# A mixture of experts in an attention block: experts' matmuls with stationary weights and 512 or 384 slots moving, weights streamed once for each group of slots, and the slot table made by matmuls

## The chip, the cores and the metric

One core of one Trainium2 chip. The time is the device time of one execution in microseconds (us), the median of several executions. The engines are PE (TensorE matmul; PEld is its weight load), DVE (VectorE), ACT (ScalarE), POOL (GpSimd) and SP (SyncE, which only issues DMAs here).

## What is computed

x is 4 x 1024 tokens of 512 features, in f32. It is layer-normalised, goes through causal attention with 16 query heads and 4 key/value heads, and the attention's result is multiplied by the silu of a mixture of experts on the same normalised rows:

```python
xn = _layernorm(x, axis=-1)
s = _L0_attn_ref(xn, Wq, Wk, Wv, Wo)
g = _silu(_L0_ffn_ref(xn, gate_w, w1, w2, w3))
x = x + s * g
```

In the mixture each token takes its 2 best of E = 8 experts (8192 token-expert pairs in all), and each expert is a gated MLP of width M = 1792:

```python
router_probs = jax.nn.softmax(x_flat @ gate_w, axis=-1)
topk_w, topk_idx = jax.lax.top_k(router_probs, TOP_K)
h = jax.lax.ragged_dot(x_rep_sort, w1, group_sizes)
h = jax.nn.silu(h) * jax.lax.ragged_dot(x_rep_sort, w3, group_sizes)
out_sort = jax.lax.ragged_dot(h, w2, group_sizes)
```

With the inputs of the reference the experts get 1058, 1011, 1002, 996, 1035, 1057, 1017 and 1016 pairs. In blocks of 128 slots that is 9, 8, 8, 8, 9, 9, 8 and 8, together 67 blocks.

## The kernel before, in words

The program has three stages, one after the other, each a block in which the five engines run their own instruction streams and meet on semaphores; the next stage starts when all engines have ended the one before.

**Route** (`stage_route`). 32 tiles of 128 tokens in 8 steps of 4: SP loads x (L170), DVE makes the statistics, POOL normalises (L246), SP stores the rows `xn` (L176), PE turns them (L325), ACT and DVE split the turned tiles into a high part (ACT's copy to fp32r, L284) and the rest (DVE's difference, L387), SP stores both (L182, L185) for the attention, and PE multiplies them with the router's weights (L336). Then DVE finds the two best experts, PE counts tokens by two matmuls (L344, L345), and DVE works out for each token its two slots, `posi` (L457). The table slot -> token is made by POOL with indirect DMAs to DRAM, one for each of 32 tiles and 2 choices (L265), in 8 rounds that each wait for the round before to land.

**Experts** (`stage_experts`). The MLP width is cut into two halves of 896. For each expert and each half, `passes` goes over the expert's blocks of 128 slots: 67 blocks, 134 passes. A pass of PE (`body`) is `up` for 448 columns of both up matrices (24 matmuls, stationary: the block's turned tokens, moving: 448 columns of weights), `turn_h` (7 transposes of the h of the pass before), `up` for the other 448 (24 matmuls), `turn_x` (4 transposes of the next block), and `down` for the pass before (21 matmuls with 512 columns of weights moving). Every product is three fp32r matmuls, high x high, high x low and low x high. ACT does the silu, DVE the product, and both split what PE has turned (L701, L771 for x; L709, L777 for h). The weights of the next half are loaded by SP in 12 pieces of 448 KB through a ring of 3 tiles (L571), and ACT and DVE split them (L587, L593) between their other work in the first two passes of a half. Weights are so loaded once: 8 experts x 11 MB. POOL gathers the block's rows by an indirect DMA (L611). The first half's output goes to DRAM, is fetched again and added (L714, L786).

**Attention** (`stage_attention`): loops of 8 query blocks over 16 rounds; it gathers each token's two expert rows (L1147). PE's inner loop there has 720 matmuls in its body, and a loop around it holds that body twice (L998, L999).

The slots of block b are rows 128 b and following of the experts' output. The change touches `Scratch`, `stage_route`, `stage_experts`, and in the attention only where the slots are read.

## Time and profile before

| | |
|---|---|
| three runs | 4750.17, 4755.15, 4755.33 us, median 4755.15 |
| the profiled execution's own time | 4765.52 us |
| its span, first to last instruction | 4763.6 us |
| PE busy | 4332.7 us, 91% of the span |
| DVE, ACT, POOL busy | 2182.9, 1684.8, 1090.5 us |
| mean granted clock of PE | 0.965 |
| moved by DMA | 318.74 MB, 67 GB/s over the span |

A busy time counts each instruction from its start to a modelled end, and matmuls overlap, so for PE the distance from one start to the next is what a matmul costs. Times in rows are counted from the start of the span. "Issue" in a row is idle time in which the engine waited for nothing that the profile shows. In rows of the order of instructions and of the profile the names are the program's tiles (e_ = experts, r_ = route, a_ = attention), output first.

### The profile page before, as it was taken

The numbers are of one execution on the slowest core, as the hardware profiler recorded it, in microseconds if no ns is written. First come the engines' busy times: TensorE is split into PE (matmuls) and PEld (weight loads), VectorE is DVE, ScalarE is ACT, GpSimd is POOL, SyncE is SP. The second block draws the span as 40 slices with busy tenths as digits, with TensorE's granted clock in tenths as the row PEclk, the third lists the DMA queues.
The fourth block names the chain that finished last, engine by engine and source line by source line (L and its number), as shares of the span: only waits on it lengthen the run. The fifth ranks groups of instructions, "written<-read, shape, count | busy, mean of one in ns | idle before, by whom it ended". The sixth has DMA issues, their size and how long they took to land. (4 is left out here: it accounts for less than half of the span.)

```text
span 4763.6 us, 68077 instructions
## 1 busy us (share of the span) xinstructions
PE 4332.7 (91%) x23141; PEld 3776.9 (79%) x23142; DVE 2182.9 (46%) x3786; ACT 1684.8 (35%) x3346; POOL 1090.5 (23%) x1568
## 2 busy tenths in 40 slices
PE   5029999999999999999978999999998999999997
PEld 4028888888888888888867888788887888788886
DVE  4131323333232223323225666666666666766666
ACT  2021222222222122222214444544455444554444
POOL 5320000000000000000003333333333333433333
PEclk8569999999999999999989999999999999999999
DMA  7231222222221222222231001210012000210002
GB/s 263 78 106 45 93 86 88 88 86 88 86 90 56 74 81 90 88 86 90 72 93 37 20 22 42 84 35 22 22 53 90 23 9 22 87 56 23 22 16 65
DMA packets 231456, 318.74 MB, mean 67 GB/s; under 512 B 16570, under 2 KB 130922, under 8 KB 231338
## 3 DMA queue, kind: packets, MB, share of 16 engines
q1 hardware_dynamic: 184138, 211.82, 14.1%
q0 software_dynamic: 17968, 52.22, 3.7%
q10 hardware_dynamic: 29232, 53.23, 3.2%
q8 instruction: 62, 1.02, 0.1%
q14 instruction: 56, 0.46, 0.0%
HBM read 241.30 MB, written 75.90 MB: 67 GB/s over the span
## 5 line engine op out<-in xcount | busy, mean ns | idle before, releaser
L641 PE MATMUL e_up<-e_up_hi,e_xth 128*128 128x448 f32 x2144 | 796.0, 371 | 15.0 <-DVE e_xtl L771 15.0
L641 PE MATMUL e_up<-e_up_hi,e_xtl 128*128 128x448 f32 x2144 | 783.8, 366 | 0.0
L641 PE MATMUL e_up<-e_up_lo,e_xth 128*128 128x448 f32 x2144 | 783.4, 365 | 0.0
L1112 POOL TENSOR_SCALAR a_prob<-a_prob,a_recip 128x896 f32<-128x896 f32 (+7 forms) x512 | 395.8, 785 | 959.0 <-DVE a_recip L1468 958.2
L1475 DVE TENSOR_TENSOR a_ptl<-a_ppt,a_pth 128x512 fp32r<-128x512 f32 x576 | 385.7, 686 | 319.9 <-ACT a_pth L1367 319.9
L1367 ACT ACTIVATE a_pth<-a_ppt 128x512 fp32r<-128x512 f32 x576 | 331.0, 596 | 515.4 <-PE a_ppt L1248 515.4
L611 POOL DMA_INDIRECT e_xg<-xn_rows,e_idx x135 | 133.1, 986 | 1583.6 <-PE e_px L632 1569.7
L777 DVE TENSOR_TENSOR e_htl<-e_ht,e_hth 128x512 fp32r<-128x512 f32 (+1 forms) x270 | 155.7, 618 | 731.0 <-ACT e_hth L709 731.0
L1357 ACT ACTIVATE a_prob<-a_ps,a_nmax 128x896 f32<-128x896 f32 (+7 forms) x512 | 379.2, 742 | 293.0 <-DVE a_nmax L1463 292.5
L641 PEld LDWEIGHTS e_up<-e_up_hi,e_xth 128*128 128x128 f32 x2144 | 404.0, 188 | 48.5 <-issue 14.8
L641 PEld LDWEIGHTS e_up<-e_up_lo,e_xth 128*128 128x128 f32 x2144 | 404.4, 189 | 31.7
L641 PEld LDWEIGHTS e_up<-e_up_hi,e_xtl 128*128 128x128 f32 x2144 | 403.6, 188 | 31.6
L658 PE MATMUL e_py<-e_down_hi,e_hth 128*128 128x512 f32 x945 | 383.5, 406 | 23.4 <-DVE e_htl L777 23.4
L1463 DVE TENSOR_REDUCE a_nmax<-a_ps 128x1 f32<-128x896 f32 (+7 forms) x512 | 375.2, 750 | 42.5 <-PE a_ps L1237 36.3
L658 PE MATMUL e_py<-e_down_hi,e_htl 128*128 128x512 f32 x945 | 372.3, 394 | 0.0
L658 PE MATMUL e_py<-e_down_lo,e_hth 128*128 128x512 f32 x945 | 372.2, 394 | 0.0
L1248 PE MATMUL a_ppt<-a_ident,a_prob 128*128 128x128 f32 x2304 | 329.6, 274 | 7.1 <-issue 5.4
L734 ACT ACTIVATE e_gate<-e_up 128x448 f32<-128x448 f32 x134 | 73.0, 545 | 724.6 <-PE e_up L641 696.0
L1234 PE MATMUL a_ps<-a_kth,a_qth 128*128 128x512 f32 (+3 forms) x768 | 282.2, 367 | 46.3 <-DVE a_ktl L1485 46.1
L798 DVE TENSOR_TENSOR e_h<-e_up,e_gate 128x448 f32<-128x448 f32 x268 | 165.7, 618 | 345.1 <-ACT e_gate L738 345.1
L1248 PEld LDWEIGHTS a_ppt<-a_ident,a_prob 128*128 128x128 f32 x2304 | 271.1, 141 | 55.2 <-issue 5.9
L1234 PE MATMUL a_ps<-a_ktl,a_qth 128*128 128x512 f32 (+3 forms) x768 | 268.2, 349 | 0.0
(202 smaller groups left out, 8659.1 us busy)
## 6 DMA issues: line engine op xcount, KB each, us to landing
e_ring<-in_L_ffn_w SPq DMA_DIRECT2D x204, 448.0 KB, 4.0
expert_out<-e_yo ACTq DMA_DIRECT2D x135, 256.0 KB, 2.0
e_y_first<-expert_out ACTq DMA_DIRECT2D x68, 256.0 KB, 2.7
a_raw<-in_L_attn_Wq SPq DMA_DIRECT2D x16, 1024.0 KB, 5.1
a_raw<-in_L_attn_Wo SPq DMA_DIRECT2D x16, 1024.0 KB, 5.1
r_xin<-in_L_attn_x SPq DMA_DIRECT2D x8, 1024.0 KB, 7.9
xn_rows<-r_xn SPq DMA_DIRECT2D x8, 1024.0 KB, 5.1
xt_hi<-r_xth SPq DMA_DIRECT2D x8, 1024.0 KB, 7.8
```

Of the source, the lines that this page charges most:

```text
L611: nc.gpsimd.indirect_dma_start(xg[:, :], None, sc.xn, bass.IndirectOffsetOnAxis(idx[:, 0:1], 0)).then_inc(gathered, 16)
L641: last = nc.tensor.matmul(p_up[c][w][:, 0:HN], xs[:, d, :], ws[buf][:, w, d, c * HN:(c + 1) * HN], start=(n == 0), stop=(n == 3 * DC - 1))
L658: last = nc.tensor.matmul(p_y[:, :], hs[:, m, :], ws[buf][:, m, :], start=(n == 0), stop=(n == 3 * MC - 1))
L777: nc.vector.tensor_tensor(htl[:, a:b, :], p_ht[i][:, 0:(b - a) * P].rearrange("p (m t) -> p m t", t=P), hth[:, a:b, :].bitcast(F32), ALU.s ...
L798: nc.vector.tensor_tensor(h[:, c * HN:(c + 1) * HN], p_up[c][1][:, 0:HN], gate[:, c * HN:(c + 1) * HN], ALU.mult).then_inc(h_ready, 1)
L1112: nc.gpsimd.tensor_scalar(a, a, recip[i % 2][:, h:h + 1], 1.0, ALU.mult, ALU.mult).then_inc(normed, 1)
L1234: last = nc.tensor.matmul(dst[:, a:b], q[:, h, :], k[:, a:b], start=(n == 0), stop=(n == 2 and not diagonal))
L1248: last = nc.tensor.transpose(p_pt[r % 2][:, h * P:(h + 1) * P], prob[i % 2][:, h, k * P:(k + 1) * P], ident[:, :])
L1357: nc.scalar.activation(prob[i % 2][:, h, 0:n], p_s[h % 2][:, 0:n], ACT.Exp, bias=nmax[i % 2][:, h:h + 1], accum_out=total[i % 2][:, h:h + ...
L1367: nc.scalar.activation(pth[n % 2][:, :], p_pt[r % 2][:, :], ACT.Copy).then_inc(p_hi, 1)
L1463: nc.vector.tensor_reduce(nmax[i % 2][:, h:h + 1], p_s[h % 2][:, 0:(i + 1) * P], AX_X, ALU.max, negate=True).then_inc(maxed, 1)
L1475: nc.vector.tensor_tensor(ptl[n % 2][:, :], p_pt[r % 2][:, :], pth[n % 2][:, :].bitcast(F32), ALU.subtract).then_inc(p_lo, 1)
```

## The change

- **Groups.** A block of work is now a group of 4 (WIDE) or 3 blocks of one expert. Route works out on DVE how many groups of 4 and of 3 each expert gets: 8 blocks are two 4s, 9 blocks three 3s. With the counts above these are 10 groups of 4 and 9 groups of 3, in this order, and no block is empty. The lists of experts and first rows stay in SBUF (`sc.group_expert`, `sc.group_row`), as the table of slots does (`sc.slots`).
- **Experts' matmuls.** `up(g, m, n)` makes 128 of the 1792 hidden features (m = 0 to 13) for all slots of the group: the weights are stationary, and the turned tokens move, 512 or 384 columns. h comes out with features on partitions, so it needs no turning; `down(g, m, blocks)` uses it as the stationary side, with 512 columns of w2 moving, and sums over all 14 m in one PSUM bank for each block. The order is up(0), up(1), down(0), up(2), down(1) ... up(13), down(12), turn of the next group, down(13).
- **Weights** are loaded for each group again: 7 chunks of 2 m, each with one 512 KB load for w1, w3 and w2, each into a single tile (`e_raw0` to `e_raw2`), and split into 7 places for the m. `split_plan` puts a chunk's split 4 m ahead of its use: ACT and DVE each split w1 and w3 (4 instructions of 128x512 on each of the two engines) behind the silu of an even m, and w2 (2 instructions on each) behind that of an odd m, ahead of the copy of h.
- **Output.** One store for each group; nothing is fetched and added. The zeros behind the last slot are now stored in the experts' stage (28 x 256 KB), behind the first six weight loads on SP.
- **Slot table.** DVE builds one-hot matrices of lane and block for 8 columns at a time, POOL multiplies the block's one by the token number, and PE sums 64 products in one PSUM bank; nothing of it goes to DRAM. Some 30 small DVE operations for the groups stand ahead of `posi`.
- **Route's stores.** The turned tiles have 8 buffers each, ACT and DVE no longer wait for their stores, and SP issues these 16 stores behind the last store of `xn`.

```diff
-HALVES = 2
-HM = MLP // HALVES
-MC = HM // P
-HN = HM // 2
-MIN_BLOCKS = 3
+MT = MLP // P
+WIDE = 4
+GROUPS = 31
+PAIRS = 2 * (EXPERTS + 1)
+SPARE_BLOCKS = 3
 FULL_BLOCKS = 2 * TOKENS // P
-BLOCKS = FULL_BLOCKS + MIN_BLOCKS * EXPERTS
...
+        self.slots = ctx.enter_context(nc.sbuf_tensor("slots", [P, BLOCKS + WIDE], I32))
+        self.groups = ctx.enter_context(nc.sbuf_tensor("groups", [1, 2], I32))
+        self.group_expert = ctx.enter_context(nc.sbuf_tensor("group_expert", [1, GROUPS + 1], I32))
+        self.group_row = ctx.enter_context(nc.sbuf_tensor("group_row", [1, GROUPS + 1], I32))
...
-        self.slot_token = nc.dram_tensor("slot_token", [SLOTS, 1], I32, kind="Internal").ap()
...
-        self.y = [nc.dram_tensor(f"expert_out{h}", [SLOTS + P, DM], F32, kind="Internal").ap()
-                  for h in range(HALVES)]
+        self.y = nc.dram_tensor("expert_out", [SLOTS + WIDE * P, DM], F32, kind="Internal").ap()
...
-            with sp.Fori(0, STEPS - 2) as g:
...
+            for g in range(STEPS):
                 store(g)
-                sp.wait_ge(x_loaded, 16 * (g + 2))
-                close_wait(sp, passed)
-                load(g + 2)
+                if g + 2 < STEPS:
+                    sp.wait_ge(x_loaded, 16 * (g + 2))
+                    load(g + 2)
+            for g in range(STEPS):
                 store_turned(g)
...
-            with pool.Fori(0, STEPS) as g:
...
-                for c in range(GT):
-                    for k in range(2):
-                        nc.gpsimd.indirect_dma_start(
-                            sc.slot_token, bass.IndirectOffsetOnAxis(idx[:, c, k:k + 1], 0),
-                            src[:, c:c + 1], None).then_inc(scattered, 16)
...
+            for n in range(PARTS):
+                t = n * PART % TILES
+                a = at_block[n % 2][:, :, :]
+                pool.wait_ge(at_block_ready, n + 1)
+                nc.gpsimd.tensor_tensor(a, a, tokf[:, t:t + PART].unsqueeze(2).to_broadcast([P, PART, BLOCKS]),
+                                        ALU.mult).then_inc(token_ready, 1)
...
-                act.wait_ge(gates_ready, g)
-                act.wait_ge(hi_stored, 16 * g)
...
+            for n in range(PARTS):
+                pe.wait_ge(at_lane_ready, n + 1)
+                pe.wait_ge(token_ready, n + 1)
+                for j in range(PART):
+                    last = nc.tensor.matmul(pslot[:, 0:BLOCKS], at_lane[n % 2][:, j, :], at_block[n % 2][:, j, :],
+                                            start=(n == 0 and j == 0), stop=(n == PARTS - 1 and j == PART - 1))
+                last.then_inc(part_placed, 1)
...
+            for n in range(PARTS):
+                if n >= 2:
+                    dve.wait_ge(part_placed, n - 1)
+                nc.vector.tensor_tensor(at_block[n % 2][:, :, :],
+                                        blocks[:, :].unsqueeze(1).to_broadcast([P, PART, BLOCKS]),
+                                        blk[:, n * PART:(n + 1) * PART].unsqueeze(2).to_broadcast([P, PART, BLOCKS]),
+                                        ALU.is_equal).then_inc(at_block_ready, 1)
+                nc.vector.tensor_tensor(at_lane[n % 2][:, :, :], lanes[:, :].unsqueeze(1).to_broadcast([P, PART, P]),
+                                        lane[:, n * PART:(n + 1) * PART].unsqueeze(2).to_broadcast([P, PART, P]),
+                                        ALU.is_equal).then_inc(at_lane_ready, 1)
...
+        def both_loops(eng, body):
+            wide = eng.value_load(sc.groups[0:1, 0:1], min_val=1, max_val=GROUPS)
+            total = eng.value_load(sc.groups[0:1, 1:2], min_val=2, max_val=GROUPS)
+            with eng.Fori(0, wide) as g:
+                body(g, WIDE)
+            with eng.Fori(wide, total) as g:
+                body(g, WIDE - 1)
+            return total
...
+        def split_plan(m):
+            c = m // 2 + AHEAD
+            return c // CHUNKS, c % CHUNKS, ((0, 1) if m % 2 == 0 else (2,))
...
+            def load(e, c, k, waited):
+                if waited is not None:
+                    sp.wait_ge(lo_done[k], waited)
+                    close_wait(sp, passed)
...
+                nc.sync.dma_start(dst, src).then_inc(raw_loaded[k], 16)
+            total = sp.value_load(sc.groups[0:1, 1:2], min_val=2, max_val=GROUPS)
+            e = expert_of(sp, 0)
+            for k in range(KINDS):
+                load(e, 0, k, None)
+            for k in range(KINDS):
+                load(e, 1, k, 2)
+            sp.wait_ge(zero_ready, 1)
+            nc.sync.dma_start(sc.y[P * FULL_BLOCKS:, :].rearrange("(c p) d -> p c d", p=P),
+                              zrow[:, :].unsqueeze(1).to_broadcast([P, BLOCKS + WIDE - FULL_BLOCKS, DM])
+                              ).then_inc(y_stored, 16)
+            with sp.Fori(0, total) as g:
+                e = expert_of(sp, g)
+                for c in range(AHEAD, CHUNKS):
+                    for k in range(KINDS):
+                        load(e, c, k, MT * g + 2 * c)
+                e = expert_of(sp, g + 1)
+                for c in range(AHEAD):
+                    for k in range(KINDS):
+                        load(e, c, k, MT * g + MT + 2 * c)
 
...
+            def turn_x(n, blocks):
+                pe.wait_ge(gathered, 16 * WIDE * n + 16 * WIDE)
                 for c in range(DC):
...
+            def up(g, m, n):
+                if m >= 2:
+                    pe.wait_ge(mul_done, MT * g + m - 1)
+                for k in range(2):
+                    pe.wait_ge(lo_done[k], MT * g + m + 1)
+                for k in range(2):
+                    i = 0
...
+                        for ws, xs in ((up_hi, xth), (up_lo, xth), (up_hi, xtl)):
+                            last = nc.tensor.matmul(p_up[m % 2][k][:, 0:n], ws[:, m % ROOM, k, d, :], xs[:, d, 0:n],
+                                                    start=(i == 0), stop=(i == 3 * DC - 1))
+                            i += 1
                 last.then_inc(up_done, 1)
...
+            def down(g, m, blocks):
+                pe.wait_ge(lo_done[2], MT * g + m + 1)
+                pe.wait_ge(hl_done, MT * g + m + 1)
+                if m == 0:
+                    pe.wait_ge(y_kept, 2 * g + 2)
+                for b in range(blocks):
+                    for i, (hs, ws) in enumerate(((hth, down_hi), (hth, down_lo), (htl, down_hi))):
+                        last = nc.tensor.matmul(p_y[b][:, :], hs[m % 2][:, b * P:(b + 1) * P], ws[:, m % ROOM, :],
+                                                start=(m == 0 and i == 0), stop=(m == MT - 1 and i == 2))
...
+            def body(g, blocks):
+                pe.wait_ge(xl_done, DC * g + DC)
+                for m in range(MT):
+                    up(g, m, blocks * P)
+                    if m:
+                        down(g, m - 1, blocks)
+                turn_x(g + 1, blocks)
+                down(g, MT - 1, blocks)
...
+            def split(c, k, number):
+                act.wait_ge(raw_loaded[k], 16 * number + 16)
+                for n in range(2):
+                    nc.scalar.activation(place(up_hi, down_hi, k, 2 * c + n), halves(k, n), ACT.Copy
+                                         ).then_inc(hi_done[k], 1)
...
+                for m in range(MT):
+                    act.wait_ge(up_done, MT * g + m + 1)
+                    nc.scalar.activation(gate[m % 2][:, 0:n], p_up[m % 2][0][:, 0:n], ACT.Silu).then_inc(silu_done, 1)
+                    later, c, kinds = split_plan(m)
+                    for k in kinds:
+                        split(c, k, CHUNKS * g + CHUNKS * later + c)
+                    act.wait_ge(mul_done, MT * g + m + 1)
+                    nc.scalar.activation(hth[m % 2][:, 0:n], h[m % 2][:, 0:n], ACT.Copy).then_inc(hh_done, 1)
+                keep_x(g + 1, blocks)
...
+                for b in range(2):
+                    last = nc.scalar.activation(yo[:, b, :], p_y[b][:, :], ACT.Copy)
+                last.then_inc(y_kept, 1)
+                act.wait_ge(y_kept, 2 * g + 4)
+                nc.scalar.dma_start(sc.y[bass.ds(row * P, n), :].rearrange("(b p) d -> p b d", p=P),
+                                    yo[:, 0:blocks, :]).then_inc(y_stored, 16)
...
+                for m in range(MT):
+                    dve.wait_ge(silu_done, MT * g + m + 1)
+                    nc.vector.tensor_tensor(h[m % 2][:, 0:n], p_up[m % 2][1][:, 0:n], gate[m % 2][:, 0:n], ALU.mult
+                                            ).then_inc(mul_done, 1)
+                    later, c, kinds = split_plan(m)
+                    for k in kinds:
+                        split(c, k, CHUNKS * g + CHUNKS * later + c)
+                    dve.wait_ge(hh_done, MT * g + m + 1)
+                    nc.vector.tensor_tensor(htl[m % 2][:, 0:n], h[m % 2][:, 0:n], hth[m % 2][:, 0:n].bitcast(F32),
+                                            ALU.subtract).then_inc(hl_done, 1)
+                keep_x(g + 1, blocks)
...
-                    nc.gpsimd.indirect_dma_start(yg[k][:, :], None, sc.y[1],
+                    nc.gpsimd.indirect_dma_start(yg[k][:, :], None, sc.y,
```

The order of PE's instructions in the experts' loop. Before, one pass (the last matmuls of the first `up`, the turns, the second `up`, the next block's turns, the `down`):

```order
L641 MATMUL e_up_1<-e_up_hi,e_xtl 128x448
L650 MATMUL e_ht<-e_ident,e_h 128x128 x7
L641 MATMUL e_up_0<-e_up_hi,e_xth 128x448
...
L641 MATMUL e_up_1<-e_up_hi,e_xtl 128x448
L629 ISA
L632 MATMUL e_px<-e_ident,e_xg 128x128 x4
L670 REGISTER_ALU
L658 MATMUL e_py<-e_down_hi,e_hth 128x512
```

Now, from one `up` to the `down` of the m before and the next `up`:

```order
L709 MATMUL e_up_1<-e_xtl,e_up_hi 128x512
L718 ISA
L721 MATMUL e_py<-e_down_hi,e_hth 128x512
L721 MATMUL e_py<-e_down_lo,e_hth 128x512
L721 MATMUL e_py<-e_down_hi,e_htl 128x512
...
L704 REGISTER_ALU
L709 MATMUL e_up_0<-e_xth,e_up_hi 128x512
```

The 7 turns of h are gone, the moving side of `up` is the tokens and 512 long (384 in the second loop), and between an `up` and its own `down` there stand the `down` before and the next `up`. The body of the first loop has 504 matmuls and 16 turns, that of the second 462 and 12.

ACT's instructions in the experts' loop, before, in the first pass of a half, the one with the most splitting:

```order
L734 ACTIVATE e_gate<-e_up_0 128x448
L709 ACTIVATE e_hth<-e_ht 128x512
L708 REGISTER_ALU
L709 ACTIVATE e_hth<-e_ht 128x384
L586 ISA
L587 ACTIVATE e_up_hi<-e_ring 128x896 x3
L738 ACTIVATE e_gate<-e_up_0 128x448
```

Now, for two m, an even and an odd one:

```order
L757 ACTIVATE e_gate<-e_up_0 128x512
L741 ISA
L743 ACTIVATE e_up_hi<-e_raw 128x512 x4
L762 ACTIVATE e_hth<-e_h 128x512
L756 REGISTER_ALU
L757 ACTIVATE e_gate<-e_up_0 128x512
L743 ACTIVATE e_down_hi<-e_raw 128x512 x2
L762 ACTIVATE e_hth<-e_h 128x512
```

The splits now stand between the silu and the copy of h in every m, where before they filled two passes of each half.

POOL at the end of route, before and now:

```order
L246 TENSOR_SCALAR r_xn<-r_xin,r_mv,r_r 128x512 x32
...
L260 REGISTER_ALU
L260 COPY r_src<-r_tok 128x4
L261 ISA
L265 DMA slot_token<-r_src,r_idx 11264x1 x8
```

```order
L272 TENSOR_SCALAR r_xn<-r_xin,r_mv,r_r 128x512 x32
L283 TENSOR_TENSOR r_at_block<-r_at_block,r_tokf 128x704 x8
L89 UNCONDITIONAL_BRANCH
```

The loop of 8 x 8 indirect DMAs has become 8 multiplications.

## Rows read from the trace of the kernel before

**Rows 1.** Windows cut at the stages: length, busy by engine, clock, DMA, GB/s

```profile
0.00:126.40 126.40, 67.80 (x288) 54.06 (x289) 52.85 (x147) 26.79 (x60) 69.44 (x49) 0.86 0.78 268
126.40:140.60 14.20, 2.04 (x4) 1.17 (x4) 11.75 (x34) 1.51 (x2) 0.00 (x0) 0.53 1.04 387
140.60:292.10 151.50, 0.00 (x0) 0.00 (x0) 0.00 (x0) 0.00 (x0) 65.68 (x88) 0.50 0.03 8
292.10:323.60 31.50, 1.47 (x5) 0.90 (x5) 19.21 (x16) 12.33 (x14) 9.99 (x9) 0.50 0.69 218
323.60:2460.90 2137.30, 2117.29 (x10719) 1893.09 (x10720) 630.73 (x928) 556.62 (x937) 159.11 (x265) 1.00 0.26 82
2460.90:2477.20 16.30, 9.04 (x30) 6.74 (x28) 2.54 (x4) 0.98 (x2) 0.03 (x1) 0.79 0.14 48
2477.20:4763.00 2285.80, 2135.04 (x12096) 1820.96 (x12096) 1465.83 (x2657) 1086.56 (x2332) 786.29 (x1157) 0.98 0.14 42
```

**Rows 2.** Timeline of PE in the experts' stage: start, duration, instruction

```profile
508.35 0.93 PE L650 MATMUL e_ht<-e_ident,e_h 128*128 128x128 f32 x7
524.06 0.93 PE L650 MATMUL e_ht<-e_ident,e_h 128*128 128x128 f32 x7
...
1008.88 0.40 PE L658 MATMUL e_py<-e_down_hi,e_htl 128*128 128x512 f32 x1
1012.98 0.39 PE L658 MATMUL e_py<-e_down_hi,e_htl 128*128 128x512 f32 x1
1013.21 0.36 PE L641 MATMUL e_up<-e_up_hi,e_xth 128*128 128x448 f32 x1
1017.26 0.36 PE L641 MATMUL e_up<-e_up_hi,e_xtl 128*128 128x448 f32 x1
```

**Rows 3.** Timeline of PE in the attention, around matmuls with 384 columns

```profile
2669.12 0.34 PE L1234 MATMUL a_ps<-a_ktl,a_qth 128*128 128x384 f32 x1
2669.47 0.22 PE L1237 MATMUL a_ps<-a_mask_r,a_ident_r 128*128 128x128 f32 x1
```

**Rows 4.** Groups of ACT and DVE on 128x512: busy, mean ns, idle before

```profile
L387 DVE TENSOR_TENSOR r_xtl<-r_ptx,r_xth 128x512 fp32r<-128x512 f32 x32 | 19.9, 683 | 8.4 <-ACT r_xth L284 8.4
L284 ACT ACTIVATE r_xth<-r_ptx 128x512 fp32r<-128x512 f32 x32 | 17.2, 603 | 19.3 <-PE r_ptx L325 19.3
```

**Rows 5.** The timeline around the making of the slot table

```profile
19.91 3.65 PE L325 MATMUL r_ptx<-r_ident,r_xn 128*128 128x128 f32 x16 [19.91 <-POOL r_xn L246]
116.61 0.37 SPq L176 DMA_DIRECT2D xn_rows<-r_xn  x1
131.97 1.19 PE L344 MATMUL r_pcnt<-r_both,r_before 128*128 128x256 f32 x2 [5.82 <-issue]
140.39 0.19 DVE L457 CAST r_posi<-r_posf 128x64 int32<-128x64 f32 x1
278.36 0.97 POOL L265 DMA_INDIRECT slot_token<-r_src,r_idx  x1 [0.30 <-issue]
```

**Rows 6.** One line of POOL in the attention: count, duration in ns min/median/max

```profile
L1119 POOL TENSOR_TENSOR a_qk<-a_rc,a_rs x128: 1260/1287/1302, 2508.8 to 4693.1; 128x512 f32<-128x512 f32 x128
```

**Rows 7.** DMA issues, KB each, median us to landing; a window with w2's pieces loading

```profile
e_ring<-in_L_ffn_w SPq DMA_DIRECT2D x204, 448.0 KB, 4.0
expert_out<-r_zrow SPq DMA_DIRECT2D x1, 6144.0 KB, 20.7
...
1017.00:1030.00 13.00, 11.95 (x62) 10.38 (x61) 8.42 (x11) 7.54 (x12) 1.16 (x2) 1.00 0.81 244
```

**Rows 8.** Timeline of PE at the jumps back of the attention's inner and outer loop

```profile
2684.49 0.22 PE L1237 MATMUL a_ps<-a_mask_r,a_ident_r 128*128 128x128 f32 x1
2684.55 1.04 PE L1248 MATMUL a_ppt<-a_ident,a_prob 128*128 128x128 f32 x8
...
3109.15 1.09 PE L1248 MATMUL a_ppt<-a_ident,a_prob 128*128 128x128 f32 x8 [2.63 <-issue]
3669.88 1.61 PE L1248 MATMUL a_ppt<-a_ident,a_prob 128*128 128x128 f32 x8 [2.77 <-issue]
```

567 lines of the change are left out of this document (242 added, 325 removed).

## The prediction

> **What bounds the kernel now.** I first cut the span into stages by windows [rows 1]. The experts' loop is 2137.3 us long and PE is busy in 2117.3 of them at a clock of 1.00; ACT and DVE are busy in under a third, DMA 26%. The attention takes 2285.8 us and is not changed. Ahead of the experts' loop lie 323.6 us, and in the 151.5 us from 140.6 to 292.1 no engine but POOL works: it issues the 64 indirect DMAs of the slot table. So the change can win in two places: where nothing but POOL works, all that is taken out counts; in the experts' loop only what takes work from PE counts.
>
> Next I read what PE's work costs from the distance between starts [rows 2]. The 18 matmuls with 512 columns from 1008.88 to 1012.98 take 0.2278 us each, the 20 with 448 columns from 1013.21 to 1017.26 take 0.2025. An undisturbed pass, from turn to turn, takes 524.06 - 508.35 = 15.71 us. Of these 48 x 0.2025 + 21 x 0.2278 = 14.50 are matmuls, so its 11 turns take 1.21, 0.11 each. In the attention a matmul with 384 columns takes (2669.47 - 2669.12) / 2 = 0.175 [rows 3]. All three lengths cost a fixed 0.015 us beside their columns at 2.4 GHz; none waits for its weight load.
>
> **The change part by part**, against the profiled execution (4765.5 us; 10.4 above the median of the runs shown, which I take off at the end).
>
> 1. *PE in the experts' loop.* Before: 134 passes x 15.71 = 2105.1 us, and 2137.3 were measured, so 32.2 are the cold start and waits for splits. Now a group of 4 has 14 x 24 = 336 matmuls of 512 for `up`, 14 x 12 = 168 for `down` and 16 turns: 504 x 0.2278 + 16 x 0.11 = 116.6 us. A group of 3 has 336 x 0.175 + 126 x 0.2278 + 12 x 0.11 = 88.8. 10 x 116.6 + 9 x 88.8 = 1965.2. The multiply-adds are the same as before; the win is the turns (22 for a block before, 4 now, 18 x 67 x 0.11 = 133 us) and a few fixed costs less. For the waits I take 16 us, half of before: the cold start (24 matmuls at 1.2 GHz, some 4 us) and 0.6 for each of 19 group ends. The bounds are 0 and 60 (3 us for each end). Term: 1981 - 2137 = **-156** (-172 to -112).
>
> What hides the rest. An instruction of ACT or DVE on 128x512 takes 0.60 or 0.68 us [rows 4]. Behind an even m ACT does silu, four splits and the copy of h, 6 x 0.6 = 3.6, and DVE's last difference ends some 1.3 us later: `down(m)` can start 4.9 us after `up(m)`. PE has `down(m-1)` and `up(m+1)` in between, 2.73 + 5.47 = 8.2 us for a group of 4, 2.05 + 4.2 = 6.25 for 3. At the end of a group the copies of the turned x (4 on each engine, 2.4 us and one more difference) lie beside `down(13)`, 2.7 or 2.05 us and what the turns leave; that is where I expect the 0.6. The weights: 19 groups x 11 MB = 209 MB instead of 88, one chunk of 1.57 MB in 2 m, 12.5 to 16.4 us, 96 to 126 GB/s. Before, the stretch with w2's pieces moved 244 GB/s at 81% busy, and a load of 448 KB landed in 4.0 us [rows 7]; a tile of raw weights is free for 8 us or more ahead of its next split. If that cover goes, ACT stands at the split, the copy of h is late and PE waits at `down`.
>
> 2. *The slot table.* Gone: everything from `posi` at 140.6 to the next stage at 292.1 [rows 1, 5]. New: a net 32 small DVE operations at 0.205 (they stand that far apart in the chain of 14.2 us) and 3 behind `posi`, 7.2 us. Then 8 parts. DVE's share of a part is 704 + 1024 elements, by rows of 512 in 0.68 at most 2.3 us, at one element a cycle 1.9, so 15.6 to 18 for all. POOL multiplies 704 elements: 1.29 x 704 / 512 = 1.8 us [rows 6]. PE has 64 f32 products with 88 columns; one f32 product shows as two instructions [rows 5], and a cold 128x128 one stands 3.65 / 16 = 0.23 from the next, so 64 x 2 x 0.23 = 29 us cold and 14 warm. With two buffers the slowest sets the pace: between 16 and 32 us. I take 25, nearer the cold end, since PE comes in from a clock of 0.53. With 2 us for the last copies: 140.6 + 7.2 + 25 + 2 = 174.8. The 16 stores of the turned tiles (16.8 MB) start behind the last store of `xn` at 116.6 [rows 5] and take 43 to 63 us at the 387 and 268 GB/s of rows 1: until 160 to 180, about beside it. Term: 175 - 292 = **-117** (-127 to -95).
>
> 3. *Start of the experts' stage.* Before, 31.5 us until the first `up`, behind 12 pieces. Now two rounds of three loads: reads of the lists 2, load 5 (three at once), split 1.5, load 6, split 2, copies of x 3: 20 us. **-11** (-16 to 0).
>
> 4. *The zeros.* 28 x 256 KB = 7.3 MB go out on SP's queue right behind the first six loads; 6.1 MB took 20.7 us to land [rows 7], so 24 here, until some 36 us into the stage. Chunk 2 stands behind it. ACT needs it after `up(0)`, at 27, and stands until about 38; `down(0)` is then 6 us late, and PE is cold for a little. **+8** (0 to +25). The Trainium skill (DMA: Bandwidth & Descriptors, Queues, rings and completion order) says that an engine's descriptors are consumed in ring order, and SP owns one ring on each; by that the late chunk is certain. By its other sentence there, that data of different queues interleave, it would be none if the zeros went out from ACT.
>
> 5. *The end of the stage.* Before, 16.3 us behind the last pass: 7 turns, a wait, 21 matmuls at half clock, the store. Now two copies and one store of 768 KB: 6. **-10** (-12 to -6).
>
> 6. *Attention.* The same instructions; one DVE operation less, one tensor to gather from instead of the second of two. **0** (-8 to +8).
>
> Sum: -156 - 117 - 11 + 8 - 10 = -286. 4765.5 - 286 = 4479.5 for a profiled execution, **4469** for the median.
>
> **The rivals.**
>
> - *PE's code at the jump back.* The body of the new loop is 520 matmuls long, each with its weight load. At the jump back of the attention's outer loop (1440 matmuls) PE stands 2.63 and 2.77 us for nothing that the trace shows, and it comes back with a clock of half speed; at that of the inner loop (720 matmuls) 2684.49 is followed by 2684.55, no gap [rows 8]. The new body is shorter than the one without a gap, so I give this little. If it stood at every end: 19 x (2.7 + 1.6 for the clock) = +82, 4551. The Trainium skill (Runtime: NRT & Kernel Launch, Instruction fetch mechanics) says that a taken branch whose target is not in the current two-page window waits for a fetch; a window of two pages would hold 512 instructions and the rival would be true here, the 2048 that it gives for PE's memory would hold the body, and the trace's loop of 720 sides with the latter. 6%.
> - *The stores of the turned tiles end the route stage.* At 200 GB/s, as when small packets or reads go beside them, 84 us: 116.6 + 84 = 201 instead of 175, +26, 4495. For it: 16 stores in a row that were spread before. Against it: 387 GB/s in the window of stores alone. 10%.
> - *The splits stand ahead of the copy of h.* If ACT's and DVE's chain behind an even m takes 3 us more than I count (semaphores, PSUM read by both), 7.9 us against 6.25 for groups of 3: 63 x 1.65 = +104, 4573; groups of 4 still hide it. 5%.
> - *Slower than before: the stream of weights becomes the bound.* Each raw tile is single: its next load is issued only when its split is done. A chunk's turn (133 of them, 14.8 us on average) would have to grow by over 286 / 133 = 2.15 us, so the load of w1 or w3 would have to land 13 us after its issue instead of 4.0 (14.8 + 2.2 less the 4 until a tile is split). At a landing of 13 us the time is 4469 + 292 = 4761, and each us more adds 133: at 14 us 4894. For it: 2.4 times the bytes in rows of 1 KB, gathers beside them. Against: 244 GB/s with rows of 512 B. 3%.
> - *The change doesn't do what it says:* the groups aren't 4s and 3s. The counts of the inputs say 10 and 9. 1%.
>
> **How the numbers follow.** The forecast holds 75%: its terms' ends give 4440 to 4520 or so, not all bad at once. The others are above it, so the range goes further up: **4435 to 4550**. About 0.2%, 10 us, is what a measurement can tell from no change. Faster by more: 0.95; within: 0.01; slower: 0.04.
>
> **What would show it.** Matmuls of `up` 0.228 and 0.175 us apart; groups 117 and 89 us long; PE idle under 2 us at the group ends, and no "issue" there; the route stage ending at about 175, with the last table product, not a DMA, ahead of the end; the first `up` 20 us into the stage; one stall of some 6 us at the first `down`, behind a late chunk; the attention as long as before. It would be wrong if PE waits in every second m for the difference of h, or ACT for raw weights.

## The result, and the profile after

The changed kernel takes 4501.46 us (median of four runs, 4499.48 to 4502.14), the kernel before beside it 4755.24: a ratio of 0.9467 (95% interval 0.9451 to 0.9484). That is 32 us above the forecast. Of the profiled executions, 4502.1 us was measured where the sum gave 4479.5. The windows of the changed kernel, cut at its stages as in [rows 1] (route, the chain behind the logits, slot table, start of the experts' stage, experts' loop, end of that stage, attention):

```profile
0.00:126.85 126.85, 63.98 (x288) 51.06 (x288) 51.44 (x147) 26.39 (x61) 70.79 (x56) 0.89 0.46 152
126.85:147.50 20.65, 3.06 (x8) 1.51 (x8) 17.16 (x66) 1.50 (x2) 0.00 (x0) 0.52 1.03 380
147.50:181.08 33.58, 28.39 (x128) 27.60 (x128) 18.37 (x24) 0.00 (x0) 18.21 (x9) 0.50 0.55 203
181.08:201.37 20.29, 3.53 (x17) 3.31 (x17) 10.15 (x16) 9.21 (x17) 8.82 (x12) 0.58 0.91 318
201.37:2179.00 1977.63, 1967.44 (x9466) 1716.05 (x9466) 857.67 (x1434) 753.42 (x1452) 73.06 (x92) 1.00 0.40 127
2179.00:2184.25 5.25, 0.00 (x0) 0.00 (x0) 0.69 (x1) 1.08 (x2) 0.00 (x0) 0.82 0.39 150
2184.25:4500.40 2316.15, 2148.50 (x12096) 1828.38 (x12096) 1464.22 (x2656) 1088.38 (x2332) 786.81 (x1157) 0.98 0.13 41
```

Against [rows 1] that is, up to the end of route, 181.1 instead of 292.1 (-111.0); start of the experts' stage 20.3 instead of 31.5 (-11.2); loop 1977.6 instead of 2137.3 (-159.7); its end 5.3 instead of 16.3 (-11.0); and the attention 2316.2 instead of 2286.4 (+29.8), in the same instructions of PE. Together -263.1. The first thing to see is that the unchanged stage holds the miss.

**The experts' loop** went as forecast. POOL copies its list of rows once for each group, when PE has turned the group's x, so these rows (start, duration) give the length of a group:

```profile
444.02 0.18 POOL L672 COPY e_idx<-slots 128x4 int32 x1 [110.31 <-PE e_up L696]
...
560.03 0.18 POOL L672 COPY e_idx<-slots 128x4 int32 x1 [110.29 <-PE e_up L696]
...
1909.03 0.19 POOL L672 COPY e_idx<-slots 128x4 int32 x1 [83.66 <-PE e_up L696]
...
1998.40 0.18 POOL L672 COPY e_idx<-slots 128x4 int32 x1 [83.66 <-PE e_up L696]
```

Groups of 4 take 116.0 us, groups of 3 take 89.4; 10 and 9 of them make 1964.6. The remaining 13.0 lie in the first group. There the loads of chunk 2 are issued at 196.17, behind the zeros, and ACT gets to split them at 219.44 (the timeline of SP, ACT and PE):

```profile
192.34 0.46 SPq L652 DMA_DIRECT2D expert_out<-e_zrow  x1
...
196.17 48.68 SPq L643 DMA_DIRECT2D e_raw<-in_L_ffn_w  x9
...
209.31 0.60 ACT L757 ACTIVATE e_gate<-e_up 128x512 f32<-128x512 f32 x1 [7.02 <-PE e_up L709]
...
219.44 1.15 ACT L743 ACTIVATE e_up_hi<-e_raw 128x512 fp32r<-128x512 f32 x2 [9.53 <-DMA e_raw<-in_L_ffn_w]
...
223.75 0.79 PE L721 MATMUL e_py<-e_down_hi,e_hth 128*128 128x512 f32 x1 [9.03 <-DVE e_htl L809]
```

PE's 9.03 us before the first `down` are the only wait in the loop that the profile lists; none stands at the group ends.

**The slot table** took 31.8 us for its 8 parts, from the first one-hot matrix to PE's last product:

```profile
148.27 0.89 DVE L535 TENSOR_TENSOR r_at_block<-r_blocks,r_blk 128x704 f32<-128x704 f32 x1
...
149.25 2.27 POOL L283 TENSOR_TENSOR r_at_block<-r_at_block,r_tokf 128x704 f32<-128x704 f32 x1 [32.03 <-DVE r_at_block L535]
150.22 2.05 DVE L535 TENSOR_TENSOR r_at_block<-r_blocks,r_blk 128x704 f32<-128x704 f32 x1
...
151.66 28.44 PE L368 MATMUL r_pslot<-r_at_block,r_at_lane 128*128 128x88 f32 x128 [7.09 <-POOL r_at_block L283]
```

PE runs 28.44 us at a clock of 0.50 without a gap that the timeline separates, 0.222 us for each of 128 instructions; what stands ahead of it (3.4 us) is the fill of the first part.

**The attention.** Its waits hold one line that the kernel before does not have. Columns: who waits for what, us in total, times, longest:

```profile
DVE a_ptl L1478 <- issue: 38.5, 8, 6.3
...
PE a_po L1263 <- DVE a_ptl L1478: 22.0, 23, 1.9
```

In the kernel before PE's line reads 9.8 us in 15 times and DVE has no line of "issue". The 8 places, three of them here from DVE's timeline, lie at the jumps back of its loops: six at the inner loop (4.2 to 4.5 us), two at the outer (6.3):

```profile
2400.02 1.29 DVE L1478 TENSOR_TENSOR a_ptl<-a_ppt,a_pth 128x512 fp32r<-128x512 f32 x2 [4.45 <-issue]
...
2538.78 1.29 DVE L1478 TENSOR_TENSOR a_ptl<-a_ppt,a_pth 128x512 fp32r<-128x512 f32 x2 [4.44 <-issue]
...
2833.00 1.29 DVE L1478 TENSOR_TENSOR a_ptl<-a_ppt,a_pth 128x512 fp32r<-128x512 f32 x2 [6.32 <-issue]
```

And the DMA queues that carry instructions moved more of them. The lines are queue, packets, MB, share; before and then after:

```profile
q8 instruction: 62, 1.02, 0.1%
q14 instruction: 56, 0.46, 0.0%
```

```profile
q8 instruction: 67, 1.10, 0.1%
q14 instruction: 98, 0.80, 0.1%
```

DVE stands 38.5 us, but PE does not lose its time there: behind DVE's stops it waits 12.2 us more than before (22.0 less 9.8). It loses as much again where its clock falls to half behind the wait, as it does at four of the six stops of the inner loop. These windows lie on both sides of the end of the first stop; the clock is the third number from the end:

```profile
2395.00:2400.00 5.00, 3.88 (x20) 3.04 (x18) 0.56 (x1) 2.42 (x6) 0.00 (x0) 1.00 0.01 3
2400.00:2405.00 5.00, 4.24 (x20) 3.84 (x20) 3.83 (x7) 1.27 (x3) 2.61 (x3) 0.66 0.01 2
```

Over the whole stage PE is busy 13.5 us more for the same 12096 matmuls (2148.5 for 2135.0). Another 3.0 us have nothing to do with the stops: PE waits 18.7 us for its first weights instead of 15.7, and every run of the changed kernel with PE's program of the attention left alone has this (18.2 to 19.5; 15.7 to 16.4 in the runs of the kernel before). Its cause is open. Together these are 28.7 of the 29.8 us.

So the suspicion at this point: DVE's program is longer ahead of the attention, its loops lie elsewhere, and at each jump back it now waits for its code.

### The profile page after: what moved, and what is told of

Same layout as the page of the kernel before. It is cut to its first block, busy times and chain, and to the rows that moved or that the text cites. A ratio compares the mean times of both kernels' runs of the same rounds, so it can differ in the third digit from the quotient of the medians.

```text
span 4500.4 us, 65231 instructions
## 1 busy us (share of the span) xinstructions
PE 4214.9 (94%) x22002; PEld 3627.9 (81%) x22002; DVE 2419.7 (54%) x4342; ACT 1880.0 (42%) x3864; POOL 957.7 (21%) x1324
## 4 chain that ended last, share of the span: by engine, by line
PE 39%; issue 4%; DVE 4%; ACT 2%; SPq 1%; DMA 0%; POOL 0%; DVEq 0%; ACTq 0%; POOLq 0%
PE a_ps L1237 8%; PE a_po L1263 8%; PE a_pm L1187 6%; PE a_pm L1280 6%; PE a_ppt L1251 5%; PE a_pm L1202 3%; PE a_ps L1202 1%; PE a_ppt L1213 1%; PE a_ps L1240 1%; DVE a_nmax L1466 1%; ACT a_wh L1383 1%; DMA a_yg<-expert_out,a_idx 0%; DVE a_rs L1446 0%; DVE a_wl L1502 0%; DVE a_ptl L1478 0%
## 5 line engine op out<-in xcount | busy, mean ns | idle before, releaser
L709 PE MATMUL e_up<-e_xth,e_up_hi 128*128 128x512 f32 (+1 forms) x2128 | 774.7, 364 | 5.3 <-DVE e_xtl L796 5.3
L709 PE MATMUL e_up<-e_xtl,e_up_hi 128*128 128x512 f32 (+1 forms) x2128 | 774.6, 364 | 0.0
L709 PE MATMUL e_up<-e_xth,e_up_lo 128*128 128x512 f32 (+1 forms) x2128 | 774.1, 364 | 0.0
L803 DVE TENSOR_TENSOR e_h<-e_up,e_gate 128x512 f32<-128x512 f32 (+1 forms) x266 | 167.1, 628 | 1086.8 <-ACT e_gate L757 1086.8
L757 ACT ACTIVATE e_gate<-e_up 128x512 f32<-128x512 f32 (+1 forms) x266 | 145.7, 548 | 1149.0 <-PE e_up L709 1149.0
L709 PEld LDWEIGHTS e_up<-e_xth,e_up_hi 128*128 128x128 f32 x2128 | 400.0, 188 | 54.8 <-issue 5.5
L709 PEld LDWEIGHTS e_up<-e_xth,e_up_lo 128*128 128x128 f32 x2128 | 400.0, 188 | 48.5
L709 PEld LDWEIGHTS e_up<-e_xtl,e_up_hi 128*128 128x128 f32 x2128 | 399.9, 188 | 44.0
L789 DVE TENSOR_TENSOR e_up_lo<-e_raw,e_up_hi 128x512 fp32r<-128x512 f32 x540 | 336.6, 685 | 20.0 <-ACT e_up_hi L743 20.0
L743 ACT ACTIVATE e_up_hi<-e_raw 128x512 fp32r<-128x512 f32 x540 | 295.2, 622 | 67.8 <-DMA e_raw<-in_L_ffn_w 67.8
```

The source lines that it names most:

```text
L709: last = nc.tensor.matmul(p_up[m % 2][k][:, 0:n], ws[:, m % ROOM, k, d, :], xs[:, d, 0:n], start=(i == 0), stop=(i == 3 * DC - 1))
L743: nc.scalar.activation(place(up_hi, down_hi, k, 2 * c + n), halves(k, n), ACT.Copy).then_inc(hi_done[k], 1)
L789: nc.vector.tensor_tensor(place(up_lo, down_lo, k, m), halves(k, n), place(up_hi, down_hi, k, m).bitcast(F32), ALU.subtract).then_inc(lo_d ...
```

## The experiments

Most ran on other chips than the first comparison, where the kernel before took 4765 to 4771 us; I compare stages, and times by the ratio. A time with an interval comes from several executions, the others from one. "Attention" is the span less the start of that stage; in the four traces without a stop of an inner loop or of the last loop (the kernel before, the same with 137 and with 143 memsets, and the run with everything together) it took 2286.4, 2286.6, 2291.1 and 2287.1 us.

**DVE's loops moved: 113, 256 and 16 instructions.**

```diff
+            for n in range(113):
+                nc.vector.memset(pad[:, n:n + 1], 0.0)
             for d in range(DC):
                 split_qkv(0, d)
```

> The changed kernel with 113 one-column memsets ahead of DVE's program in the attention, where DVE waits 16.7 us for its first weights anyway (at 0.06 us each they take 7). They move DVE's loops of the attention to places that differ from those of the kernel before by 256 instructions. Theory A: the attention's 29.8 us more (2316.1 instead of 2286.4) come from DVE's 8 stops of 4.2 to 6.3 us at its jumps back, and these depend only on where DVE's loop lies in its program. Then the 8 rows of issue are gone, the attention takes 2286 to 2289 and the run some 4472. Theory B: they come from something that the change does to the attention (another tensor to gather from, other data in flight). Then the stops stay and the run takes 4502.

4484.07 us, a ratio of 0.9408 (0.9392 to 0.9424) instead of 0.9467. That is 17.4 us less than the changed kernel; the attention takes 2294.5 us, 21.7 less, and the stages ahead of it took 3.1 more in this execution. Waits and instruction queues:

```profile
PE a_ppt L1252 <- issue: 10.7, 4, 3.3
PE a_po L1264 <- DVE a_ptl L1479: 10.0, 15, 1.1
DVE a_ptl L1479 <- issue: 2.4, 1, 2.4
```

```profile
q8 instruction: 85, 1.39, 0.1%
q14 instruction: 69, 0.57, 0.0%
```

Seven of DVE's 8 stops are gone and its queue is back from 98 packets to 69: theory A. Not all of the 29.8 us came back, and 2294.5 is 5.5 above the range I expected: PE, whose program was not touched, now stopped at four jumps instead of two (10.7 us instead of 5.2) and its queue went from 67 packets to 85. The first wait for weights was still 18.2 us.

> The changed kernel with 256 memsets at the same place. Should the place count modulo 256 instructions, the 8 stops stay as they are (4502, plus what the longer lead costs, 0 to 5). Should they have gone merely because the program was moved or because DVE starts later, they are gone here too (4472 to 4478).

The 8 stops stay, and the attention takes 2314.7:

```profile
DVE a_ptl L1479 <- issue: 39.3, 8, 6.5
```

So neither a later start of DVE nor the mere shift takes them away, and a shift by 256 is as good as none.

> The changed kernel with 16 memsets at the same place. If a stop needs the loop's first instructions to lie just ahead of a boundary, a shift of 16 is enough to take it away (4472); if any place in a broad stretch stops, the 8 stops stay (4502).

The 8 stops are gone (in their place two of 1.06 us in the last loop), the attention takes 2297.5. Here too PE stopped at four jumps (11.3 us). A shift of 16 is enough for DVE.

**The same in the kernel before.**

> The kernel before with 143 one-column memsets at the same place, which puts DVE's loops of the attention exactly where the changed kernel has them. Theory A: it gets the 8 stops of DVE and the attention grows by 27 to 31 us, to 4783 in all. Theory B: nothing beyond the memsets themselves, 4755 to 4757.

4767.52 us, a ratio of 1.0002 (0.9992 to 1.0011), and not one stop of DVE at a jump back; the attention took 2291.1. This expectation failed: the same place by count in the program of the kernel before does nothing.

> The kernel before with 137 memsets instead of 143. The theory of places in its second form: a loop touches a fourth packet only if it begins 119 to 127 behind a multiple of 128; with 143 memsets the kernel before had 123 by its own program and no stop, so its program must lie 5 to 10 instructions further on than that of the changed kernel, and with 137 it falls on 122 to 127. Then there are 8 stops of DVE and the attention takes some 2312 to 2317 us instead of 2286 to 2291. If there are none again, the place of the loop is not the whole cause.

Again none: attention 2286.6, 58 packets on DVE's queue. That my count holds within the changed kernel but not in the kernel before is shown; why, is open.

**PE's loops moved by 64 products.**

```diff
             pe.wait_ge(mask_split, 1)
+            for _ in range(64):
+                nc.tensor.matmul(p_m[:, 0:P], mask_r[:, :], ident_r[:, :], start=True, stop=True)
```

> The changed kernel with 64 products on PE ahead of the attention's first product, nothing else. They move PE's last loop of the attention to 242 behind a multiple of 256, as in the kernel with the table in fp32r, and the inner one to 30. Theory of places: two stops of PE of some 5.1 us at the jumps back of the last loop (near 4102 and 4243 us), none at the inner loop; with DVE's 8 stops as they are the attention takes 2322 to 2329 us. If the stops of the kernel in fp32r came from anything else, PE stops only at the two jumps of the outer loop and the attention takes 2314 to 2317.

PE's timeline has the two stops at the places named:

```profile
4108.02 1.48 PE L1251 MATMUL a_ppt<-a_ident,a_prob 128*128 128x128 f32 x8 [4.52 <-issue]
...
4250.20 1.97 PE L1251 MATMUL a_ppt<-a_ident,a_prob 128*128 128x128 f32 x8 [5.36 <-issue]
```

The attention took 2334.6, 6 us above my range: DVE's two stops at the outer loop grew to 7.9 and 8.1 us, and PE's wait for DVE went from 22.0 to 27.1. Moving PE's program brings stops of PE, then, as moving DVE's brings stops of DVE. Its own place is not all that counts for PE, though: with 113 and with 16 memsets on DVE it stopped at two more jumps without having been moved.

**The zeros on another queue.** The store was issued by ACT behind `keep_x(0, WIDE)` instead of by SP.

> The changed kernel with the store of the zeros issued by ACT behind its copies of the first turned x, on ACT's own queue, instead of by SP ahead of the loads of chunk 2. Theory: in the changed kernel chunk 2 was issued at 196.2 us behind the zeros and split at 219.4, ten us after the silu of m = 0 (209.3); the late chunk is what PE waited 9.0 us for at the first down, and the first group took 129.2 us instead of 116.0. On another queue the loads share the DMA engines with the zeros but don't stand behind them: the split comes at 211 to 214, PE waits 0 to 3 us and the first group takes 117 to 121, the whole 8 to 12 us less. Rival: what counts is the 7.3 MB in flight, not the queue; then the split still comes at 217 to 220 and the first group still takes 126 to 129.

ACT splits chunk 2 at 210.39, right behind the silu of 209.89; PE has no wait in the loop; the first group takes 120.4 us from turn to turn instead of 131.7, and the stage ends 10.0 us earlier (2174.22). The zeros themselves needed 32.1 us to land instead of 25.6:

```profile
e_raw<-in_L_ffn_w SPq DMA_DIRECT2D x405, 512.0 KB, 4.3
...
expert_out<-e_zrow ACTq DMA_DIRECT2D x1, 7168.0 KB, 32.1
```

The order on the queue was the cost, not the bytes. The Trainium skill (DMA: Bandwidth & Descriptors, Queues, rings and completion order) has both halves, ring order on one queue and data of different queues interleaving, and the trace agrees with both.

**The slot table in fp32r.**

```diff
-        at_lane = [sb(f"r_at_lane{n}", [P, PART, P]) for n in range(2)]
-        at_block = [sb(f"r_at_block{n}", [P, PART, BLOCKS]) for n in range(2)]
+        at_lane = [sb(f"r_at_lane{n}", [P, PART, P], F32R) for n in range(2)]
+        at_block = [sb(f"r_at_block{n}", [P, PART, BLOCKS], F32R) for n in range(2)]
```

> The changed kernel with the one-hot tiles of the slot table in fp32r instead of f32, so that each of the 64 products is one instruction of PE instead of two (a product stood 0.444 us from the next at half clock). Theory: PE set the pace of the 8 parts (3.5 us each, POOL 2.3, DVE 2.1), so POOL is now the slowest and the parts take 8 x 2.3 + 4 = 22 us instead of 31.9; the stage ends at some 171 instead of 181. Rival: with the parts faster the stores of the turned tiles and of the table end the stage, at 175 or later, and half of it is lost.

The parts take 27.0 us, not 22, the stage ends at 177.97 with the copy of the table; no store stands at the end. One part repeats every 3.1 us, and the timeline says why:

```profile
155.31 1.76 DVE L535 TENSOR_TENSOR r_at_block<-r_blocks,r_blk 128x704 fp32r<-128x704 f32 x1 [0.21 <-PE r_pslot L368]
156.47 1.90 PE L368 MATMUL r_pslot<-r_at_block,r_at_lane 128*128 128x88 f32 x8 [1.20 <-POOL r_at_block L283]
...
156.99 1.21 DVE L539 TENSOR_TENSOR r_at_lane<-r_lanes,r_lane 128x1024 fp32r<-128x1024 f32 x1
157.15 2.27 POOL L283 TENSOR_TENSOR r_at_block<-r_at_block,r_tokf 128x704 fp32r<-128x704 f32 x1 [0.83 <-DVE r_at_block L535]
```

The comparison that takes DVE 0.89 us alone takes 1.76 beside POOL's multiplication. It does not merely run slower: both here (157.07 against 156.32) and in the second part of the changed kernel (152.27 against 151.52) it ended 0.75 us behind the end of POOL's multiplication. The comparison of 128x1024, which starts just ahead of POOL, took 1.21 us all the same. PE is idle 1.2 us in each part, so the pace is now DVE and POOL, one behind the other. The stage ended 3.1 us earlier, but the first `up` began 1.8 us earlier (199.62) and the attention only 0.2 (2184.04): at the first `down` PE waited 10.0 us for the chunk behind the zeros instead of 9.0. The run as a whole came out no faster (4514.70 us where the kernel before took 4769.82): its attention took 2329.0, with DVE's 8 stops as before and two more of PE at 4102 and 4244, of 5.2 and 5.1 us. PE's program is 128 instructions shorter with these products. The shift by 64 products above was made to test that.

**The weights loaded twice.**

> The changed kernel with every load of weights issued twice on SP's queue, first into a tile that nothing reads and then into its own; ACT waits for both. 418 MB in place of 209 in the experts' loop. It measures how far the rival of the stream was. A chunk's turn is 12.8 us in groups of 3 and 16.6 in groups of 4, and takes 3.1 MB now: 246 and 190 GB/s, beside the 244 that a window of the kernel before moved. Theory: groups of 4 stay at 116.0 us; those of 3 stay at 89.4 or grow by up to 5; the first group takes 20 to 30 us more, since the first nine loads are doubled. Should a chunk's latency count twice instead (each tile is single and waits for its split), groups of 4 grow as well, by over 5 us each.

```profile
600.00:1300.00 700.00, 700.00 (x3139) 581.14 (x3138) 282.62 (x457) 251.63 (x462) 23.98 (x30) 1.00 0.65 209
1500.00:2100.00 600.00, 599.15 (x3179) 559.96 (x3178) 288.14 (x502) 249.35 (x508) 24.00 (x30) 1.00 0.82 265
```

At 209 and 265 GB/s both kinds of group stay at 116.0 and 89.4 us; a load of 512 KB lands in 5.2 us instead of 3.9. Only the start cost: the first `up` began at 213.80 instead of 201.37 and the stage ended 14.4 us later, less than the 20 to 30 that I had expected. With the DMA 0.82 busy in the groups of 3, twice the bytes is near what the stream can bear.

**ACT loaded further.**

> The changed kernel with each of ACT's four splits of w1 and w3 done twice in every even m (the first time into a tile that nothing reads): 4 x 0.57 = 2.3 us more on ACT between silu and the copy of h. It measures the cover of the chain. The prediction counted 4.9 us from up(m) to down(m) against 8.2 of other PE work in groups of 4 and 6.25 in groups of 3. With 7.2 groups of 4 stay at 116.0 us and groups of 3 take 7 x 0.95 = 6.7 us more each, 89.4 to 96: 60 us in all. If the chain is in truth shorter by over 1 us, nothing changes; if the splits also delay the next silu and so the h after it, groups of 4 grow as well.

PE's waits in the stage, and two of them from the timeline, first in a group of 4 with what ACT did ahead of it, then in one of 3:

```profile
PE e_py L722 <- DVE e_htl L813: 36.1, 19, 10.1
```

```profile
689.60 1.28 ACT L761 ACT_TABLE_LOAD   x1 [1.81 <-issue]
692.08 0.60 ACT L761 ACTIVATE e_gate<-e_up 128x512 f32<-128x512 f32 x1 [1.20 <-PE e_up L710]
...
698.41 0.49 PE L722 MATMUL e_py<-e_down_hi,e_hth 128*128 128x512 f32 x1 [0.92 <-DVE e_htl L813]
...
1491.47 0.58 PE L722 MATMUL e_py<-e_down_hi,e_hth 128*128 128x512 f32 x1 [1.96 <-DVE e_htl L813]
```

Groups of 4 take 117.2 us, those of 3 take 91.2 or 92.8 by turns. There is one wait for each group, at its first `down`: 0.92 us in groups of 4, 1.96 in groups of 3. The load of the table of silu ahead of it is not the cause. It stands in the groups of 4 alone, and ACT has ended it 1.2 us before PE's `up` lets the silu start. The cause is the order of PE: between `up(0)` and `down(0)` there is no `down` of an m before, only `up(1)`, 5.5 us in a group of 4 and 4.2 in a group of 3. From the end of `up(m)` to the difference of h it takes 6.0 us in a group of 3 with the extra splits and 4.2 without. In all other m nothing waits, since there PE's other work is 8.2 and 6.25 us long. The expectation, like the prediction, counted this longer cover for every m. Where a group of 3 took 92.8 us, PE's clock fell behind the wait (0.67 from 1490 to 1495 us, 0.66 from 1675 to 1680); where it took 91.2 it did not (1.00 from 1584 to 1589).

So in the changed kernel the first `down` of a group of 3 has nothing to spare: 4.2 us of chain beside 4.2 of `up(1)`. In one of them DVE's difference ended at 1650.99 and `down(0)` began at 1651.23, where PE could have begun at 1650.94.

**The turns doubled in the kernel before.**

```diff
-                        last = nc.tensor.transpose(p_ht[i][:, (m - a) * P:(m - a + 1) * P], h[:, m * P:(m + 1) * P],
-                                                   ident[:, :])
+                        for _ in range(2):
+                            last = nc.tensor.transpose(p_ht[i][:, (m - a) * P:(m - a + 1) * P],
+                                                       h[:, m * P:(m + 1) * P], ident[:, :])
```

> The kernel before with each of its 7 turns of h in a pass made twice, to the same place. It measures what a turn costs PE in the experts' loop, on which term 1 rests: 134 x 7 x 0.11 = 103 us more in the experts' loop if PE bounds it and a turn costs its distance of 0.11 (2137 to 2240). If the turns lay beside waits, less; if a turn also makes PE wait for the split of h behind it, up to 134 x 1 us on top.

```profile
517.37 1.69 PE L651 MATMUL e_ht<-e_ident,e_h 128*128 128x128 f32 x14
...
533.86 1.69 PE L651 MATMUL e_ht<-e_ident,e_h 128*128 128x128 f32 x14
```

An undisturbed pass takes 16.49 us instead of 15.71, so a turn costs 0.11. From the first `up` to the end of the stage it is 78 us more, not 103: of the 25 us that are missing, 16.8 fell into PE's waits for h, which shrank from 23.4 us (16 times) to 6.6 (7 times). The whole run grew by 132 us, since the attention, again untouched, took 2340.7 instead of 2286.4: PE's program ahead of it is 98 instructions longer by my count, PE stopped 18 times at 10 jumps back, for 39.4 us, and its instruction queue carried 134 packets instead of 62.

**Everything together.**

> The changed kernel with four edits: the zeros from ACT's queue (first group 120.4 us between turns instead of 131.7), the slot table in fp32r (3.8 us less from its start to the stage's end), 24 memsets on DVE ahead of the attention, and 30 products into a bank that is written again, on PE at the same place (PE waits 18 us for its first weights there). Theory of places: the instruction queues move DVE's program in packets of 8.2 KB (128 instructions of 64 B) and PE's in packets of 16.4 KB (256). DVE's loop of 266 instructions that begins 123 behind a multiple of 128 touches 4 packets, one that begins less than 119 behind it touches 3; PE's loop of some 1639 touches 8 if it begins more than 153 behind a multiple of 256, else 7. The stops came with 4 on DVE and with 8 on PE. Here DVE's two loops begin at 19 and 3, PE's at 90 and 46: no stop at a jump of an inner loop on either, only the two at the outer loop of PE; the attention takes 2286 to 2290 us and the run is 40 to 44 us below the changed kernel, a ratio of 0.937 to 0.939 to the kernel before. If places don't decide, the attention takes 2294 or more.

4459.35 us, a ratio of 0.9349 (0.9336 to 0.9361): 6.5% below the kernel before. The run is 42 us below the changed kernel, as expected (44 in the profiled executions), and that is 0.9 points; the ratio fell by 1.2, below the range I had given it, because the kernel before took 4770.74 us beside this run and 4755.24 beside the first. Experts' loop and attention by windows, and the attention's waits for nothing:

```profile
196.82:2169.20 1972.38, 1966.03 (x9466) 1715.41 (x9466) 858.02 (x1435) 754.43 (x1454) 73.00 (x92) 1.00 0.41 128
2169.20:4456.30 2287.10, 2140.86 (x12126) 1825.92 (x12126) 1466.01 (x2680) 1087.22 (x2332) 786.08 (x1157) 0.98 0.14 42
```

```profile
DVE a_ptl L1481 <- issue: 6.6, 2, 3.4
...
PE a_ppt L1252 <- issue: 4.2, 2, 2.1
```

The stops left are those at the outer loop, on PE as expected and two of DVE that I had not. The attention is back at 2287.1.

## Why the prediction was right and where it was wrong

The sign and most of the size were right. By its own terms:

1. **PE in the experts' loop**, and **4. the zeros**: forecast -156 + 8 = -148, measured -159.7 (140.5 from 2105.1 us of passes to 1964.6 of groups, 19.2 from what stands beside them, 32.2 before and 13.0 now). The groups' lengths were right to 0.6 us each. For waits I took 16 us beside the zeros' stall; there was none at a group end, and the first group's 13.0 us hold all of it, of which the zeros' place in the queue is some 11. The stall was 9.0 us instead of "some 6". The price of a turn on which the win rests is measured too, 0.11 in an undisturbed pass; over the whole loop of the kernel before, a quarter of the added turns cost nothing. What hides the rest was counted too favourably in one place: "PE has `down(m-1)` and `up(m+1)` in between" does not hold for m = 0, where the 4.2 us of `up(1)` in a group of 3 were just enough. It cost some 0.3 us a group here, and 1.8 us more of chain cost 1.96.
2. **Slot table**: forecast -117, measured -111. The chain ended 7 us later, as said. The step that missed is "I take 25": the cold end of 29, which stood in the working, was right, and the fill of the first part came on top (31.8). POOL's part took 2.27 us instead of 1.8, which did not count.
3. **Start of the stage**: 20.3 us for 20.
5. **End of the stage**: 5.3 for 6.
6. **Attention**: forecast 0 (-8 to +8), measured +29.8. This is the step that failed, and alone it is more than the 22.6 us that the sum was short; the other terms together came out some 7 us better than forecast. So the sum came closer than its terms did: two errors of opposite sign met in it. "The same instructions" was true and did not carry: they lay at other places of DVE's program, and DVE stopped at 8 jumps back. That moving its loops by 16 or by 113 instructions takes most of that away, and by 256 nothing, is shown. About 3 us of the 29.8 are another thing, the longer first wait for weights, whose cause is open.

The forecast was short by 32 us, not 22.6, for a second reason. I took 10.4 us off at the end, by which the profiled execution of the kernel before stood above its median; that of the changed kernel took 4502.14 and stands 0.7 above its own.

Of the rivals, the first had named this very mechanism (an engine's code at the jump back) for PE in the new experts' loop, where it did not occur; it was weighed only where code was new, not where old code was moved. The stores of the turned tiles did not end the route stage. The splits ahead of the copy of h had 2 us to spare in groups of 3 except at m = 0, where they had nothing, and the stream of weights had nearly a factor of 2. The price given for that rival was not reached by any run: with 2.3 us more on ACT the chain was 6.0 us, still under 6.25.

## What to carry to other kernels

Ahead of a loop whose engine has little slack, an edit of any earlier stage can cost tens of us by moving the loop in the program: look in the trace for idle time of "issue" at the jumps back and at the packets of the instruction queues, and try a few idle instructions where the engine waits anyway. Measure each try: here the count of instructions did not carry from one kernel to the other, and moving one engine's loops brought stops on another. A bulk store that nobody waits for belongs on another queue than the loads that somebody does. In a chain of engines through two buffers, a product that PE makes once, cold, costs its price at 1.2 GHz, and the first part's fill comes on top.

## What the runs showed of the hardware

- **Loops that are fetched again.** Packets of q8 are 16.4 KB (1.10 MB / 67) and of q14 8.2 KB (0.80 MB / 98); q14 follows DVE's stops and q8 those of PE. The trace has the time of each packet, and the packets go with the stops jump by jump. In the kernel before and in the changed one with 113 memsets, q14 moves nothing in the second and third pass through an inner loop of the attention; in the changed kernel it moves 5 packets in each of these passes, and DVE stops at the head of each. With 64 products more, q8 moves 9 packets in each of the two passes of the last loop where PE stops, and none there in the changed kernel; with the turns doubled it moves 9 in every such pass. A stop at the jump back of an inner loop is so a loop that is fetched again.
- **What decides it** is shown only in part. 256 more instructions brought q14 two more packets with the same 8 stops (98 to 100), so a packet of q14 holds 128 instructions, 64 B each, and by that a packet of q8 holds 256. By my count of the program, DVE's loop of 266 instructions was fetched again where it touched 4 packets and not where it touched 3, in all runs of the changed kernel (also with 16 memsets, where it is the last loop that touches 4: 6 and 5 packets, but stops of only 1.06 us), and PE's last loop of some 1639 where it touched 8. What does not fit: the kernel before with 143 and with 137 memsets, and PE's two additional stops with 113 and with 16 memsets on DVE, at passes where q8 moved 9 packets though PE's program lay where it had lain. So place decides for DVE within the changed kernel (0, 16, 113, 256), and moving PE's program brings stops of PE (64 products more, and 128 instructions less with the table in fp32r); the rule of packets is only argued.
- The Trainium skill (Runtime: NRT & Kernel Launch, Instruction fetch mechanics) says that a branch out of the fetched window waits for a fetch, and that memory is refilled in blocks of 16 KiB. The trace agrees on the wait (4.2 to 6.3 us on DVE) and on PE's packets of 16.4 KB; DVE's packets were half of that, and there the measurement decides.
- **DVE beside POOL.** One comparison of 128x704 on DVE took 0.89 us alone and 1.76 to 2.05 where it started while POOL multiplied a tile of the same size, and then ended 0.75 us behind POOL. One of 128x1024 that started just ahead of POOL took 1.21 to 1.22 with POOL beside it.
